# Quantised low-rank linear layer: activations turned and split in one place, six landing places, three low-rank terms from whole factors

### What does this kernel compute?

```python
def _L0_cond_ref(x, weight, scale_log, codebook, lora_A, lora_B):
    lora_delta = lora_B @ lora_A * (LORA_ALPHA / LORA_RANK)      # (1024, 64) @ (64, 1024), times 0.5
    cb = codebook / jnp.clip(jnp.max(jnp.abs(codebook)), 1e-08)  # 8 codes
    scale = jnp.exp(scale_log)                                   # one scale for a group of 128
    wg = (weight + lora_delta).reshape(O, I // GROUP, GROUP)
    normalized = wg / scale
    thresholds = (cb[:-1] + cb[1:]) * 0.5
    idx = jnp.searchsorted(thresholds, normalized, side='left')
    quantized = cb[idx]
    w = quantized - normalized + normalized
    w_q = (w * scale).reshape(O, I)
    w_eff = w_q + lora_delta
    return x @ w_eff.T
out = x + _L0_cond_ref(...)   # x is (8, 256, 1024) f32, O = I = 1024
```

### Which lines change?

The turned activations go to a place of their own for all 16 tiles, which is the memory of `xl` (a tensor allocated and released gets its place given to the next one), and x_lo subtracts in place. Token tiles land in six places in place of three. The low-rank factor A is loaded once early, once later; the terms of row tiles 0, 1 and 2 come from the whole f32 factors, and the split of the factors on ScalarE and GpSimd moves behind the tokens. For row tiles 0 and 1 the diagonal is added by a small TensorE matmul. The order of the cells stays; the operations around them stand in another order on each engine.

```diff
-    XRING = 3
+    SLOT = (0, 1, 2, 3, 4, 5, 0, 1, 3, 4, 5, 0, 1, 5, 0, 1)
+    CELLS = [(j, c) for j in range(NJ) for c in range(NC)]
+    DIRECT = 3
...
         xh = sb("xh", [P, KT, NX * P], F32R)
+        with nc.sbuf_tensor("xt_whole", [P, KT, NX * P], F32) as xw:
+            pass
...
+        with nc.sbuf_tensor("a_whole", [2 * R, I], F32) as aw:
+            pass
         at = sb("at", [2 * R, I], F32R)
         bh = sb("bh", [2 * R, NJ, P], F32R)
+        with nc.sbuf_tensor("bt_whole", [R, NJ, P], F32) as bfull:
+            pass
         bl = sb("bl", [2 * R, NJ, P], F32R)
...
-        araw = un[0:2 * R, 1, :]
         braw = v[:, 0, 0:NJ * R].rearrange("p (j r) -> p j r", r=R)
-        bfull = osb[0:R, 0, :, :].rearrange("r t e -> r (t e)").rearrange("r (j p) -> r j p", j=NJ)
+        atmp = xraw[R:2 * R, 0, :, :].rearrange("r t i -> r (t i)")
...
         def x_slot(n):
-            return (xraw[:, n % XRING, :, :] if n % XRING < 2 else
-                    osb[:, 1, :, :].rearrange("p t e -> p (t e)").rearrange("p (t i) -> p t i", t=NA))
-        def xT(n):
-            return osb[:, 2 + n % 2, :, :].rearrange("p t e -> p (t e)")
+            return (xraw[:, SLOT[n], :, :] if SLOT[n] < 2 else
+                    osb[:, SLOT[n] - 2, :, :].rearrange("p t e -> p (t e)").rearrange("p (t i) -> p t i", t=NA))
...
             def load_w(j):
-                if j == 1:
-                    sp.wait_ge(s_al, 1)
-                    sp.wait_ge(s_delta, 2)
...
             def load_x(n):
-                if n >= XRING:
-                    sp.wait_ge(s_xT, n - XRING + 1)
+                before = [m for m in range(n) if SLOT[m] == SLOT[n]]
+                if before:
+                    sp.wait_ge(s_xT, before[-1] + 1)
                 for a in range(NA):
-                    sp.dma_start(x_slot(n)[Q * a:Q * (a + 1), :, :], xt[n, a]).then_inc(s_x[n % XRING], 16)
+                    sp.dma_start(x_slot(n)[Q * a:Q * (a + 1), :, :], xt[n, a]).then_inc(s_x[SLOT[n]], 16)
...
-            for n in range(2):
-                sp.dma_start(araw[R * n:R * (n + 1), :], lora_a).then_inc(s_a, 16)
+            sp.dma_start(aw[0:R, :], lora_a).then_inc(s_a, 16)
             load_w(0)
             for n in range(4):
                 load_x(n)
             load_w(1)
-            for n in range(4, 10):
+            for n in range(4, NX - 1):
                 load_x(n)
             load_w(2)
-            for n in range(10, NX):
-                load_x(n)
+            load_x(NX - 1)
+            sp.dma_start(aw[R:2 * R, :], lora_a).then_inc(s_a2, 16)
...
             def low_rank_first(j):
+                if j >= 2:
+                    pe.wait_ge(s_sum, 2 * (j - 1))
                 for h in range(2):
-                    last = nc.tensor.matmul(acc[:, BANK_D + 2 * j + h, :], bfull[:, j, :], araw[0:R, N * h:N * (h + 1)],
+                    last = nc.tensor.matmul(acc[:, BANK_D + 2 * (j % 2) + h, :], bfull[:, j, :], aw[0:R, N * h:N * (h + 1)],
                                             start=True, stop=True)
                 last.then_inc(s_delta, 1)
...
             def turn_weight(j, h):
                 pe.wait_ge(s_sum, 2 * j + h + 1)
-                if h == j // KH:
-                    pe.wait_ge(s_diag, j + 1)
+                if j >= 2 and h == j // KH:
+                    pe.wait_ge(s_diag, j - 1)
                 if 2 * j + h >= 1:
                     pe.wait_ge(s_wl, 2 * j + h)
@@ -255,6 +269,11 @@
                     last = nc.tensor.matmul(acc[:, BANK_W, P * k:P * (k + 1)],
                                             v[:, j % 2, P * (KH * h + k):P * (KH * h + k + 1)], ident[:, :],
                                             start=k == 0, stop=k == KH - 1, is_transpose=True)
+                if j < 2 and h == 0:
+                    pe.wait_ge(s_minus, 1)
+                    last = nc.tensor.matmul(acc[:, BANK_W, P * j:P * (j + 1)], minus[:, :], minus[:, :],
+                                            start=False, stop=True, skip_group_check=True)
                 last.then_inc(s_wT, 1)
...
-            pe.wait_ge(s_a, 32)
+            pe.wait_ge(s_a, 16)
             pe.wait_ge(s_bf, 1)
             low_rank_first(0)
             low_rank_first(1)
             turn_weight(0, 0)
             subtract_wh(0, 0)
-            for j in range(NJ):
-                for c in range(NC if j < NJ - 1 else NC - 1):
-                    if c == NC - 1 and j + 1 < NJ:
+            cell_half(0, 0, 0)
+            turn_weight(0, 1)
+            low_rank_first(2)
+            subtract_wh(0, 1)
+            cell_half(0, 0, 1)
+            for c in (1, 2):
+                for h in range(2):
+                    cell_half(0, c, h)
+            turn_weight(1, 0)
+            subtract_wh(1, 0)
+            cell_half(0, 3, 0)
+            turn_weight(1, 1)
+            subtract_wh(1, 1)
+            cell_half(0, 3, 1)
+            for j, c in ((1, 0), (1, 1), (1, 2)):
+                for h in range(2):
+                    cell_half(j, c, h)
+            pe.wait_ge(s_ah, 1)
+            pe.wait_ge(s_al, 1)
+            pe.wait_ge(s_bl, 2)
+            low_rank(DIRECT)
+            for j in range(1, NJ):
+                for c in range(NC - 1 if j == 1 else 0, NC if j < NJ - 1 else NC - 1):
+                    if c == NC - 1:
                         turn_weight(j + 1, 0)
                     cell_half(j, c, 0)
-                    if j == 0 and c == 0:
-                        turn_weight(0, 1)
-                        subtract_wh(0, 1)
-                    if c == NC - 1 and j + 1 < NJ:
-                        if j == 0:
-                            subtract_wh(1, 0)
+                    if c == NC - 1:
                         turn_weight(j + 1, 1)
                     cell_half(j, c, 1)
-                    if j == 0 and c == NC - 1:
-                        subtract_wh(1, 1)
                     if c == 0 and j + 2 < NJ:
...
             def x_hi(n):
                 act.wait_ge(s_xT, n + 1)
-                nc.scalar.copy(xh[:, :, P * n:P * (n + 1)], xT(n).rearrange("p (k t) -> p k t", k=KT)
-                               ).then_inc(s_xh, 1)
+                s = slice(P * n, P * (n + 1))
+                nc.scalar.copy(xh[:, :, s], xw[:, :, s]).then_inc(s_xh, 1)
...
-            act.wait_ge(s_a, 32)
-            nc.scalar.copy(at[:, :], araw).then_inc(s_ah, 1)
...
                         x_hi(X_AT[(h, k)])
+            mask(1, 0)
+            w_hi(0, 1)
             x_hi(6)
-            w_hi(0, 1)
+            w_low(0, 1)
+            for k in range(1, TH):
+                mask(1, k)
+                x_hi(6 + k)
+            x_hi(13)
+            x_hi(14)
+            w_hi(1, 0)
+            w_low(1, 0)
+            x_hi(15)
+            w_hi(1, 1)
+            w_low(1, 1)
+            act.wait_ge(s_a2, 16)
+            act.wait_ge(s_delta, DIRECT)
+            act.wait_ge(s_xT, last_in_slot(0) + 1)
+            nc.scalar.copy(atmp.bitcast(F32R), aw[R:2 * R, :]).then_inc(s_atmp, 1)
+            nc.scalar.copy(at[0:R, :], aw[0:R, :]).then_inc(s_ah, 1)
             for k in range(TH):
-                mask(1, k)
-                if k == 0:
-                    w_low(0, 1)
-                x_hi(7 + k)
-            x_hi(NX - 2)
-            x_hi(NX - 1)
-            for j in range(1, NJ):
+                mask(2, k)
+            for j in range(2, NJ):
                 for h in range(2):
                     w_hi(j, h)
...
-                dve.wait_ge(s_x[n % XRING], 16 * NA * (n // XRING + 1))
-                if n >= 2:
-                    dve.wait_ge(s_xl, n - 1)
-                nc.vector.transpose(xT(n), x_slot(n).rearrange("p t (k d) -> p k t d", d=Q)
+                dve.wait_ge(s_x[SLOT[n]], 16 * NA * sum(SLOT[m] == SLOT[n] for m in range(n + 1)))
+                nc.vector.transpose(xw[:, :, P * n:P * (n + 1)], x_slot(n).rearrange("p t (k d) -> p k t d", d=Q)
                                     ).then_inc(s_xT, 1)
...
             def evacuate(j, c):
-                n = NC * j + c
+                n = cell_no(j, c)
                 dve.wait_ge(s_main, n + 1)
-                if n == 0:
-                    dve.wait_ge(s_bl, 2)
-                if n == 1:
-                    dve.wait_ge(s_xT, NX - 1)
-                if n >= 2 and n < NC:
-                    dve.wait_ge(s_xl, NX - 3 + n)
+                if j == 0:
+                    dve.wait_ge(s_xT, last_in_slot(2 + c) + 1)
...
+            x_turn(0)
             add_low_rank(0, 0)
-            x_turn(0)
             add_low_rank(0, 1)
             x_turn(1)
...
             x_turn(6)
-            x_turn(7)
             for k in range(TH):
                 for h in range(2):
                     pick(1, k, h)
-                x_turn(8 + k)
+                x_turn(7 + k)
                 if k == 3:
                     evacuate(0, 0)
             evacuate(0, 1)
-            x_turn(NX - 1)
+            x_turn(14)
+            finish(1, 0)
+            x_turn(15)
```

(119 more changed lines are left out.)

### What does the profiler show before the change?

How to read it: one execution, slowest core, us unless ns; L and a number is a source line. 1 busy time by engine, 2 the same in 40 slices (tenths; PEclk the granted TensorE clock), 3 DMA queues, 4 the chain that set the end, 5 groups by cost and what they waited for, 6 DMA issues and landing times.

```text
span 239.1 us, 2608 instructions
## 1 busy us (share of the span) xinstructions
PE 207.0 (87%) x900; PEld 165.7 (69%) x900; DVE 149.0 (62%) x251; ACT 98.1 (41%) x109; POOL 66.9 (28%) x41
## 2 busy tenths in 40 slices
PE   0860383988689999999999999999999999999993
PEld 0510252767468888888888888888888888888893
DVE  0988876999807855776487648664866488521110
ACT  3859557876217604640553055304530453000000
POOL 1079979998940004000400040004000300000000
PEclk9999997697999999999999999999999999999999
DMA  6990897998000444621004447210044440001555
GB/s 134 230 210 3 223 216 207 232 230 212 0 3 0 88 88 91 147 63 54 3 0 88 88 91 164 72 27 0 4 88 88 88 91 0 0 0 24 106 107 116
DMA packets 47100, 21.96 MB, mean 92 GB/s; under 512 B 37744, under 2 KB 45936, under 8 KB 47088
## 3 DMA queue, kind: packets, MB, share of 16 engines
q1 hardware_dynamic: 44768, 21.51, 39.8%
q10 hardware_dynamic: 2320, 0.30, 0.8%
HBM read 13.41 MB, written 8.39 MB: 91 GB/s over the span
## 4 chain that ended last, share of the span: by engine, by line
PE 73%; DVE 9%; POOL 6%; issue 5%; ACT 2%; DMA 2%; SPq 1%; DVEq 0%; POOLq 0%
PE acc L279 21%; PE acc L281 21%; PE acc L280 21%; POOL xl L643 5%; DVE v L510 5%; PE acc L255 3%; DVE osb L492 3%; DMA un<-in_L_cond_lora_A_dram 2%; PE acc L233 2%; PE acc L242 1%; PE acc L243 1%; ACT xh L335 1%; PE acc L295 1%; PE acc L294 1%; PE acc L293 1%
## 5 line engine op out<-in xcount | busy, mean ns | idle before, releaser
L279 PE MATMUL acc<-xh,wh 128*128 128x512 f32 x248 | 100.9, 407 | 5.0 <-POOL xl L643 3.6
L281 PE MATMUL acc<-xh,wl 128*128 128x512 f32 x248 | 99.0, 399 | 0.0
L280 PE MATMUL acc<-xl,wh 128*128 128x512 f32 x248 | 98.9, 399 | 0.0
L510 DVE COPY_PREDICATED v<-masks,acc 128x512 f32<-128x512 int32 x112 | 74.2, 723 | 3.0 <-ACT masks L353 1.2
L353 ACT ACTIVATE masks<-un,nthr 128x1024 f32<-128x1024 f32 x49 | 55.9, 1153 | 22.2 <-DVE v L510 21.1
L279 PEld LDWEIGHTS acc<-xh,wh 128*128 128x128 f32 x248 | 48.0, 193 | 16.2 <-issue 5.4
L545 DVE STREAM_TRANSPOSE osb<-acc 128x512 f32<-128x512 f32 x31 | 22.2, 715 | 56.7 <-PE acc L281 56.6
L281 PEld LDWEIGHTS acc<-xh,wl 128*128 128x128 f32 x248 | 48.0, 194 | 10.5
L280 PEld LDWEIGHTS acc<-xl,wh 128*128 128x128 f32 x248 | 48.2, 194 | 9.7
L637 POOL TENSOR_TENSOR un<-un,rscale 128x1024 f32<-128x1024 f32 x7 | 13.3, 1902 | 104.1 <-DVE un L500 104.1
L643 POOL TENSOR_TENSOR xl<-osb,xh 128x1024 fp32r<-128x1024 f32 x16 | 38.0, 2392 | 2.8 <-ACT xh L335 2.4
(11 more groups left out here) (62 smaller groups left out, 86.3 us busy)
## 6 DMA issues: line engine op xcount, KB each, us to landing
out_dram<-osb SPq DMA_DIRECT2D x60, 128.0 KB, 2.5
xraw<-in_x_dram SPq DMA_DIRECT2D x44, 128.0 KB, 3.6
un<-in_L_cond_weight_dram SPq DMA_DIRECT2D x32, 128.0 KB, 3.0
osb<-in_x_dram SPq DMA_DIRECT2D x20, 128.0 KB, 3.5
un<-in_L_cond_lora_A_dram SPq DMA_DIRECT2D x2, 256.0 KB, 4.0
v<-in_L_cond_lora_B_dram SPq DMA_DIRECT2D x4, 64.0 KB, 2.7
out_dram<-osb SPq DMA_DIRECT2D x4, 64.0 KB, 2.0
out_dram<-osb ACTq DMA_DIRECT2D x4, 64.0 KB, 2.2
```

The source lines that it names most:

```text
L279: nc.tensor.matmul(acc[:, n % 2, :], wh[:, j % 2, k, :], xh[:, k, toks], start=k == 0, stop=False)
L280: nc.tensor.matmul(acc[:, n % 2, :], wh[:, j % 2, k, :], xl[:, k, toks], start=False, stop=False)
L281: last = nc.tensor.matmul(acc[:, n % 2, :], wl[:, j % 2, k, :], xh[:, k, toks], start=False, stop=k == KT - 1)
L510: nc.vector.copy_predicated(v_half(j, h), m.bitcast(I32), codes[:, k + 1, j, :, h].unsqueeze(2).unsqueeze(3) .to_broadcast([P, NA, KH, Q]) ...
```

### How long did it take before?

| | before |
|---|---|
| median time | 242.76 us |
| the profiled execution, time / span | 240.91 / 239.1 us |
| TensorE matmul busy | 207.0 us (87%) |
| VectorE, ScalarE, GpSimd busy | 149.0, 98.1, 66.9 us |
| TensorE busy in 20:30, 30:40, 40:50, 50:60, 60:70 us | 2.30, 5.95, 9.32, 8.09, 6.88 us |
| granted TensorE clock in the same stretches | 1.00, 0.94, 0.72, 0.83, 1.00 |
| TensorE busy in 120:230 us | 110.00 us |

### What was expected?

The prediction took the start of cell (0, 3), which waits for x_lo of token tile 15, as the bound: 242.76 + 2.9 - 0.4 - 1.2 + 0.9, about 245.0 us, with 241.4 to 247.6 in 8 of 10 cases.

### Faster or slower?

Slower: a run takes 1.5% more time than it did.

The changed kernel took 247.05 us (median of 4 runs, 244.84 to 247.42) against 242.77 us; the ratio is 1.0149, with a 95% interval of 1.0079 to 1.0218. In a second timing it took 248.28 us against 242.56 us, a ratio of 1.0238 (1.0180 to 1.0297). The profiled execution took 247.42 us, with a span of 245.6 us against 239.1 us. It was the slowest of its four, and the profiled one of the kernel before (240.91 us) was faster than its median, so the two traces lie 6.5 us apart where the medians lie 4.3 us apart.

The account below looks back on a forecast made before the run.

Parts of the forecast that it names:

- the chain: From the end of cell (0, 2) to cell (0, 3): turn, split of row tile 1, x_hi, x_lo; 6.0 us, plus 2.9.
- the time moves with the start of cell (0, 3): TensorE is nearly always busy from 64.86 us, its 29 remaining cells unchanged, so that start sets the time.
- the half rate: Cell (0, 3) may begin at half rate after TensorE idles four us: at most 2.5 us more, counted as 0.9.
- cell (0, 2) 1.2 us earlier: Token tile 11 ready 0 to 2 us earlier, cell (0, 2) beginning at 53 to 54.5 us; gives back about 1.2.
- The wait behind the third whole-factor term: Between row tile 0 and 1, masks queue behind w_low(0, 1), which waits for that term on TensorE; no size given.
- 0.4 us off: The subtraction of (1, 0) already lies behind when cell (0, 3) starts: minus 0.4 us.
- The way to the other side: Tokens 4 us earlier, cell (0, 2) at full rate, cell (0, 3) 1.5 us earlier: 241.3 us; faster by over 0.2%: 0.24.

Follow-up runs that it names:

- all three orders put right: Changed kernel with token tile 15 rounded ahead of w_hi(1, 0), third whole-factor term behind the subtraction, load of tile 15 ahead of weight tile 2: 239.02 us, ratio 0.9863.
- the fastest kernel: Changed kernel with the rounding of token tile 15, the third whole-factor term and the load of tile 15 all reordered: 239.02 us against 242.56.
- both edits: Changed kernel with token tile 15 rounded ahead of w_hi(1, 0) and the third whole-factor term behind the subtraction of w_hi(0, 1): 243.04 us, ratio 0.9995.
- the changed kernel again: The changed kernel as it stands, timed a second time beside the kernel before: 248.28 us against 242.56, ratio 1.0238.

### Why the time came out so, and where the prediction stood

Cell (0, c) is row tile 0 times the c-th chunk of four token tiles, and it can't start before the low parts (x_lo) of these tiles are there. Half rate means matmuls that start 0.43 us apart, in place of 0.23.

The main cause is an order in ScalarE's list. The last token tile is rounded only after the first half of row tile 1 has been rounded and its low part written, and this can't be before TensorE has finished cell (0, 2). So behind that cell runs one chain over three engines, TensorE, ScalarE and GpSimd, until cell (0, 3) can start: 6.25 us from the last matmul of one cell to the first of the next, against 3.37 before, then 12 matmuls at half rate (5.07 us against 2.83). With only the rounding of the last token tile put ahead, the changed kernel took 242.97 us, a ratio of 0.9999 to the kernel before. With only that order put into the kernel before, that one took 245.30 us, a ratio of 1.0132 (1.0060 to 1.0203), where the change itself has 1.0149 and 1.0238. So undoing the order takes the loss away, and doing it alone makes about half of the loss: by the medians 2.3 us, against 4.3 and 5.7.

It isn't the only order that costs. The low-rank term of row tile 2, the third that is taken from the whole f32 factors, stands on TensorE ahead of a subtraction on which ScalarE's next mask waits. With only this term moved behind the subtraction, and the chain left in, the changed kernel took 243.62 us, a ratio of 1.0024 (0.9987 to 1.0061). Either repair starts cell (0, 3) about 3.5 us earlier. So in the changed kernel the two orders weigh about the same, and the rest of the change gains enough to cover one of them, but not both. What the term's place would cost in the kernel before, no run shows.

Point by point:

- The prediction said that the time moves with the start of cell (0, 3), since TensorE is busy from there to the end. It holds: in all traces the rest of the span is 174.1 to 176.5 us. In the changed kernel and its variants it is 174.1 us and what the first half of that cell loses to the half rate.
- It named the chain, gave it 6.0 us, and put its excess over the kernel before at 2.9 us, counted from the last matmul of cell (0, 2). This came out: the excess is 2.88 us (6.25 against 3.37). From the turning of row tile 1 the chain is 6.02, 6.03 and 5.99 us in the changed kernel, in the one with the term moved, and in the kernel before with the order put in.
- It expected cell (0, 2) 1.2 us earlier, and this step failed. The cell started 0.66 us later (55.23 against 54.57), and took 0.85 us more, since more of it ran at half rate behind a gap of 4.68 us: 1.51 us lost in place of 1.2 gained. Row tile 0 had been first turned 2.9 us earlier (23.23 against 26.16), so the gain was there and was lost again between the two. The wait behind the third whole-factor term was seen, but not sized: the term took 3.78 us, and VectorE lost 3.16 us waiting for the mask behind it (1.58 and 1.79 us in two executions in which the term took 2.64 and 2.88 us). With the term moved behind the subtraction alone, the cell started at 54.11 us and ran wholly at full rate.
- It gave the half rate 0.9 us in cell (0, 3), with 2.5 as the most. It cost 2.2 us (5.07 against 2.83), so it came near the most behind a gap of 4.13 us.
- It took 0.4 us off because the subtraction of the first half of row tile 1 now lies ahead of the cell. This came to little, under 0.2 us of the rest: the kernel with all three orders put right and the full rate had a rest of 174.07 us against 174.24. The change also puts the subtraction of the second half ahead of the second half of the cell, and TensorE waits 0.77 us for it; the kernel before with the chain put in keeps that one behind, and its rest is about 1 us shorter than its half rate would make it.
- The sum was 245.0 us, the measured time 247.05: the direction and the chain held, the gain ahead of it didn't come and the half rate was more than twice what it was given. By the two traces the sum reads 0.66 + 0.85 + 2.88 + 2.1 = 6.5 us, against 2.2 predicted; by the medians it is 4.3 us, and 5.7 in the second timing, since the profiled execution of the kernel before, a span of 239.1 us at a mean granted clock of 0.979, is a short one: others of that kernel spanned up to 242.5 us, at 0.964. That the two misses left the time inside the stated range is in part luck: its upper end, 247.6 us, lies 0.55 us above the first timing and below the second.
- The way to the other side that it named, at 241.3 us, asked for token tiles 4 us earlier and full rate. The changed kernel had neither. A gain was there, but covered: apart from the chain, the third term held up the masks, and token tile 15 was loaded behind weight tile 2, which nobody needed yet (VectorE waited 2.56 us for it with that tile rounded first, and 3.36 us with the term moved too). With all three put right the kernel took 239.02 us, a ratio of 0.9863 to the kernel before.

The Trainium skill, in "PSUM — Partial Sum Buffer", section "Engine vs sequencer instructions", says that the queues of ScalarE, VectorE and GpSimd are strict first in, first out. The trace of the changed kernel agrees: token tile 14 was rounded at 58.00 us, the turned token tile 15 lay ready at 62.55 us, and ScalarE, idle until 63.93 us, did the two operations listed ahead of it before it took it up at 65.64 us.

### What carries over to other kernels?

When work is moved in an engine's list, ask for each operation that is ready early what stands ahead of it there and on which engine that waits; one early operation behind one late one makes a chain over all the engines between. Price a long wait of TensorE at its length plus about two us for the half rate that may follow: here a gap of 4.13 us brought it in all four traces that have one, at 1.6 to 2.4 us, and gaps of 0.37 and 0.50 us didn't. And after a change that loses, look whether its gain is only covered: rounding the last token tile first, or moving the third low-rank term behind the subtraction, brought the time back to 243 us, and both together no further, until the load of that tile was moved as well (239.02 us).

### What was not expected of the hardware?

The half rate (matmul starts 0.42 us apart in place of 0.23) can come in the midst of a cell, with TensorE busy again for a while. Timeline of TensorE in the fastest kernel, cell (0, 2) behind a gap of 2.23 us:

```profile
53.50 0.47 PE L298 MATMUL acc<-xh,wh 128*128 128x512 f32 x1 [2.23 <-POOL xl L685]
...
54.03 0.40 PE L300 MATMUL acc<-xh,wl 128*128 128x512 f32 x1
54.27 0.42 PE L298 MATMUL acc<-xh,wh 128*128 128x512 f32 x1
54.50 0.61 PE L299 MATMUL acc<-xl,wh 128*128 128x512 f32 x1
54.91 0.63 PE L300 MATMUL acc<-xh,wl 128*128 128x512 f32 x1
...
57.89 0.41 PE L298 MATMUL acc<-xh,wh 128*128 128x512 f32 x1
```

The first matmuls start 0.23 us apart, and from 54.50 us, one us into the cell, they start 0.42 us apart until 57.89 us. The kernel before did the same in its cell (0, 2), behind a gap of 1.91 us: its starts were 0.43 us apart from 56.12 to 59.10 us, and that began 1.5 us into the cell. TensorE in that kernel:

```profile
55.80 0.52 PE L281 MATMUL acc<-xh,wl 128*128 128x512 f32 x1
56.12 0.63 PE L279 MATMUL acc<-xh,wh 128*128 128x512 f32 x1
...
59.10 0.50 PE L280 MATMUL acc<-xl,wh 128*128 128x512 f32 x1
```

The Trainium skill, in "TensorE: Matmul & The Clock Gate", section "Wait — 56ns, not 53.3ns?", gives starts 426.7 ns apart for 512 columns at 1.2 GHz and 215.7 ns at 2.4 GHz. The traces agree with the first: in cell (0, 2) of the changed kernel ten starts take 4.27 us (55.79 to 60.06 us), 427 ns each. They lie about 5% above the second: far from any gap, in the fastest kernel, twelve starts take 2.72 us (72.93 to 75.65 us), 227 ns each. With a gap of 1.41 us (the term moved) cell (0, 2) stayed at the full rate throughout, and with one of 1.96 us (both edits) it did too, so a gap of 1.91 us cost and one of 1.96 us didn't; the runs don't show what decides it.

The same low-rank term took 3.78, 2.64 and 2.88 us in three executions in which it stood at the same place of the list: the changed kernel, the one with token tile 15 rounded first, and the changed kernel again. In the first of them the turning ahead of it came behind a gap of 2.98 us and took 1.12 us, in the other two behind 1.90 and 1.89 us and took 0.66 us. Cell (0, 2) started at 55.23, 54.89 and 54.83 us. That looks alike only because row tile 0 was first turned at 23.23, 24.43 and 24.18 us: from there to the cell pass 32.00, 30.46 and 30.65 us. So 1.4 to 1.5 us more pass with the slow term, which is itself 0.9 to 1.1 us longer, and the earlier start hides it.
